# An attention and feed-forward kernel: TensorE turns the probabilities in the first two steps, two x buffers change roles, GpSimd scales and adds collected heads

## The chip, the cores and the metric

The kernel runs on one core of one Trainium2 chip. The time is the execution's time on the device in microseconds (us), as the median of several runs; smaller is better. One execution was recorded by the hardware profiler, and the rows quoted here come from that one. Engines in the rows: PE is TensorE's matmul, PEld its weight load, DVE is VectorE, ACT is ScalarE, POOL is GpSimd, SP is SyncE, which does nothing but issue DMAs; SPq and ACTq are DMA issues of SyncE and ScalarE. L642 is line 642 of the kernel.

## What is computed

For 16 batches of 256 tokens with 512 features: causal attention with 16 heads of 32, where the normalised x gives the queries and the context gives keys and values, added to x; then a gated feed-forward layer with 2048 hidden features, again on the normalised x, added to x.

```python
def reference(x, ctx, w_gate, w_up, w_down):
    q, k, v = heads(layernorm(x)), heads(ctx), heads(ctx)       # 16 heads of 32
    p = softmax(causal(q @ k.T * 32 ** -0.5))                    # 256 x 256 a head
    x = x + merge(p @ v)
    y = layernorm(x)
    return x + (silu(y @ w_gate.T) * (y @ w_up.T)) @ w_down.T
```

## The kernel before

Products must be more exact than one pass of TensorE, so operands are split into a high and a low part, and each large product is three matmuls (hi x hi, lo x hi, hi x lo).

The work is a pipeline of ten **steps**. In a step, attention runs over a pair of half-shifted batches (up to 32 heads), and feed-forward runs on the tokens that the step before attended. The first step (`FIRST`) has 16 heads and no feed-forward; it also loads all weights (24 pieces of 512 KB) and rounds them to their high parts. The second (`SECOND`) has 32 heads and feeds two token tiles of 128; it also makes the low parts of the weights on GpSimd (`gu_lo`, `dn_lo`) and stores them in DRAM. Six `MIDDLE` steps have 32 heads and feed four tiles; `LAST_HEADS` has 16 heads and four tiles, `LAST` two tiles and no heads.

A step is cut into 38 **ticks** of three parts. Each engine's program is written out by hand: it walks the same ticks and parts, and in each puts the instructions that belong there, with semaphore waits. So the order on an engine is fixed, and an instruction that waits holds up all that stands behind it on that engine. TensorE's products of the feed-forward are dealt evenly over the ticks (15 a tick with four tiles, 13 with two), and `ends` says in which part each gate, up or down sum is finished.

A head t goes like this:

- part 0 of tick t: TensorE makes the scores (L642; L636 in the first step, where the operands need not be stacked), DVE masks them, takes the row maximum and writes `probs` (L820).
- part 1: ScalarE takes the exponentials in place (L975) and the high half in fp16, `p_parts` (L1014).
- part 2: DVE makes the low half (L839).
- next tick: SP issues a DMA transpose of both halves into `pt`, one of three buffers (L501).
- part 1 of tick t + 3: TensorE multiplies `pt` with the values (L657, six matmuls), and DVE sums the parts and the row sum into `heads_out` (L849).
- After every fourth head DVE takes the reciprocal of the row sums (L856), scales the four heads (L858) and adds them to x (L866).

Every four ticks TensorE also turns a quarter of x and context (L615); ScalarE and DVE split it (L988, L828) into `split`, and SP and ScalarE issue twelve DMAs (L400) that stack the pieces for four heads; ScalarE's next split waits until they have landed. In the last ticks of a step the attended x is normalised (statistics L791, L809), turned (L671) and split for the feed-forward of the next step.

In the feed-forward, ScalarE takes the tanh of a finished gate sum (L1039), DVE multiplies (L873, which frees the gate bank, and L881), ScalarE makes the high half of h (L1043), GpSimd the low half (L1122), and DVE adds each down sum to x (L894).

The attended x stands in `x_att`. At the start of the next step SP copies it to `x_ffn` with a DMA of 1 MB within SBUF (`hand_over`, L482), and then, ahead of tick 2, loads the next x into `x_att` (`load_x`, L494). At the end of a step SP issues four stores and waits until they have landed:

```python
                for tile in step.fed:
                    sp.wait_ge(down_free, 2 + sums(i, groups - 1, tile, step) + 1)
                    sp.dma_start(target[:, tile - step.fed[0], :], fed_x(step)[:, tile, :]).then_inc(out_stored, 16)

                sp.wait_ge(out_stored, 16 * (tokens(i - 1, step.fed[-1]) + 1))
```

## Time and profile before

| what | value |
|---|---|
| median of 3 runs | 1440.74 us (1440.67 to 1442.99) |
| the profiled execution's own time | 1436.85 us |
| its span in the trace | 1434.9 us |
| busy in the span: TensorE, DVE, ScalarE, GpSimd | 92%, 67%, 41%, 23% |
| first step | 0 to 82.9 us |
| second step | 82.9 to 240.1 us |
| six middle steps | 240.1 to 1216.3 us |
| the last two steps | 1216.3 to 1434.9 us |

The span runs from the first to the last recorded event; some 2 us of the execution's time lie around it. Busy times are sums over an engine's instructions; a matmul's end is modelled, so neighbours overlap in the rows, and the distance between starts tells more than a duration. A wait for several semaphores is put down to the one that came last. The DMA share is the mean over the core's 16 DMA engines and can pass 1, as packets overlap.

### The profile page before, as it was taken

Reading aid. Unit: us, or ns where it says so; the run is one execution under the profiler, and the core shown is the slowest. Engines: PE = TensorE matmul, PEld = TensorE weight load, DVE = VectorE, ACT = ScalarE, POOL = GpSimd, SP = SyncE. Lnnn points to the kernel's source line nnn. Section 1 sums busy time; section 2 is a strip of 40 time slices with the busy share of each in tenths; the row PEclk is TensorE's granted clock in tenths of the full one; section 3 lists DMA queues with packets and bytes.
Section 4 is the critical chain, followed back from the end, with each engine's and each line's share of the span. In section 5 each row is a group of like instructions: output and inputs, shape, how many; then the busy total and the mean of one; then the engine's idle time right before and its main releaser. Section 6 shows DMA issues by size and latency. Waiting matters only on the chain.

```text
span 1434.9 us, 23005 instructions
## 1 busy us (share of the span) xinstructions
PE 1325.8 (92%) x7488; PEld 1077.9 (75%) x7488; DVE 957.2 (67%) x2604; ACT 592.2 (41%) x1229; POOL 328.5 (23%) x275
## 2 busy tenths in 40 slices
PE   5557768999999999999999999999989999999998
PEld 4456657777777777777777877777777877778898
DVE  5658885678757776677747786577757786563433
ACT  5534443444345442454345443444344542431111
POOL 1045542121212221122222211222121211211111
PEclk9999998999999999999999999999999999999999
DMA  8999996988679785987678685897668794862253
GB/s 284 251 276 270 274 265 194 236 174 202 150 200 213 167 195 152 240 180 184 174 184 208 163 205 151 223 199 184 159 199 213 159 214 140 213 149 103 88 206 132
DMA packets 311557, 278.91 MB, mean 194 GB/s; under 512 B 221840, under 2 KB 252560, under 8 KB 310544
## 3 DMA queue, kind: packets, MB, share of 16 engines
q1 hardware_dynamic: 283024, 241.25, 66.1%
q10 hardware_dynamic: 28416, 36.20, 9.8%
q8 instruction: 61, 1.00, 0.3%
q14 instruction: 56, 0.46, 0.1%
HBM read 150.99 MB, written 20.97 MB: 120 GB/s over the span
## 4 chain that ended last, share of the span: by engine, by line
PE 79%; DVE 6%; DMA 4%; issue 3%; SPq 3%; ACT 2%; ACTq 2%; POOL 1%; DVEq 0%
PE gate_ps L723 22%; PE down_ps L702 22%; PE up_ps L723 22%; PE pv_ps L657 4%; PE score_ps L642 3%; ACTq L400 2%; PE turn_ps L615 2%; DMA stacks<-split 2%; DMA pt<-p_parts 2%; SPq L400 1%; SPq L501 1%; ACT probs L975 1%; DVE x_ffn L894 1%; PE score_ps L636 1%; DMA x_in<-x_dram 1%
## 5 line engine op out<-in xcount | busy, mean ns | idle before, releaser
L1122 POOL TENSOR_TENSOR h_lo<-h_full,h_hi 128x512 fp32r<-128x512 f32 (+1 forms) x144 | 172.2, 1196 | 702.5 <-ACT h_hi L1043 702.4
L975 ACT ACTIVATE probs<-probs,neg_max 128x128 f32<-128x128 f32 (+1 forms) x512 | 210.6, 450 | 228.5 <-DVE neg_max L820 198.7
L723 PE MATMUL gate_ps<-yt_hi,gu_hi 128*128 128x512 f32 (+1 forms) x576 | 221.9, 385 | 17.8 <-DVE h_full L873 16.7
L1043 ACT ACTIVATE h_hi<-h_full 128x512 fp32r<-128x512 f32 (+1 forms) x144 | 84.2, 584 | 363.5 <-DVE h_full L881 359.1
L723 PE MATMUL gate_ps<-yt_hi,gu_lo 128*128 128x512 f32 (+1 forms) x576 | 222.4, 386 | 0.0
L839 DVE SCALAR_TENSOR_TENSOR p_parts<-probs,p_parts 128x384 f16<-128x384 f32 x256 | 165.0, 645 | 83.9 <-ACT p_parts L1014 81.6
L723 PE MATMUL up_ps<-yt_hi,gu_lo 128*128 128x512 f32 (+1 forms) x576 | 220.1, 382 | 0.0
L723 PE MATMUL gate_ps<-yt_lo,gu_hi 128*128 128x512 f32 (+1 forms) x576 | 217.7, 378 | 0.0
L723 PE MATMUL up_ps<-yt_hi,gu_hi 128*128 128x512 f32 (+1 forms) x576 | 214.6, 373 | 0.0
L723 PE MATMUL up_ps<-yt_lo,gu_hi 128*128 128x512 f32 (+1 forms) x576 | 214.1, 372 | 0.0
L820 DVE CUSTOM_DVE_ANT_0 probs<-score_ps,mask 128x128 f32<-128x128 f32 (+1 forms) x512 | 161.9, 353 | 67.6 <-PE score_ps L642 60.1
L702 PE MATMUL down_ps<-dn_hi,h_lo 128*128 128x512 f32 x498 | 201.2, 405 | 0.0
L702 PE MATMUL down_ps<-dn_hi,h_hi 128*128 128x512 f32 x498 | 199.9, 401 | 1.3 <-DVE x_ffn L894 0.7
L702 PE MATMUL down_ps<-dn_lo,h_hi 128*128 128x512 f32 x498 | 197.1, 396 | 0.0
L894 DVE TENSOR_TENSOR x_ffn<-x_ffn,down_ps 128x512 f32<-128x512 f32 x233 | 158.6, 682 | 48.6 <-PE down_ps L702 48.0
L873 DVE SCALAR_TENSOR_TENSOR h_full<-h_full,gate_ps 128x512 f32<-128x512 f32 (+1 forms) x144 | 90.0, 625 | 96.1 <-ACT h_full L1039 95.6
L657 PEld LDWEIGHTS pv_ps<-v_parts,pt 128*128 128x128 f16 x1536 | 79.9, 101 | 98.4 <-issue 79.9
L657 PE MATMUL pv_ps<-v_parts,pt 128*128 128x99 bf16 x1536 | 119.1, 216 | 32.5 <-issue 16.7
L723 PEld LDWEIGHTS gate_ps<-yt_hi,gu_hi 128*128 128x128 f32 x576 | 113.3, 197 | 37.6 <-DVE h_full L873 22.7
L1014 ACT ACTIVATE p_parts<-probs 128x384 f16<-128x384 f32 x256 | 134.2, 524 | 10.5 <-DMA pt<-p_parts 2.4
L849 DVE TENSOR_REDUCE heads_out<-pv_ps 128x66 f32<-128x198 f32 x256 | 92.1, 360 | 62.2 <-PE pv_ps L657 61.3
L723 PEld LDWEIGHTS gate_ps<-yt_lo,gu_hi 128*128 128x128 f32 x576 | 113.3, 197 | 15.7
(90 smaller groups left out, 1860.5 us busy)
## 6 DMA issues: line engine op xcount, KB each, us to landing
gu_lo<-gu_lo_dram SPq DMA_DIRECT2D x128, 512.0 KB, 4.5
dn_lo<-dn_lo_dram SPq DMA_DIRECT2D x64, 512.0 KB, 3.9
stacks<-split SPq DMA_DIRECT2D x360, 64.0 KB, 3.0
stacks<-split ACTq DMA_DIRECT2D x360, 64.0 KB, 3.6
x_in<-x_dram SPq DMA_DIRECT2D x16, 512.0 KB, 4.4
ctx_in<-ctx_dram SPq DMA_DIRECT2D x16, 512.0 KB, 5.7
gu_lo_dram<-gu_lo SPq DMA_DIRECT2D x16, 512.0 KB, 4.7
out_dram<-x_ffn SPq DMA_DIRECT2D x30, 256.0 KB, 4.4
```

Source lines behind the costliest of these rows:

```text
L657: mm = pe.matmul(pv_ps[:, tile * 3 * VP:(tile + 1) * 3 * VP], pt[:, heads(i, t) % PT, 3 * part + b], v_parts[:, keys, t % HEADS].rearrange ...
L702: mm = pe.matmul(down_bank(a, b, step)[:], (h_lo if term == 1 else h_hi)[:, hh, b * P:(b + 1) * P], dn_lo[:, dn_lo_buffer(i, a), hh] if te ...
L723: mm = pe.matmul((gate_ps, up_ps)[u][:, columns(step)], gu_lo[:, gu_lo_buffer(i, a), u, k] if term == 2 else gu_hi[:, a, u, k], (yt_lo if ...
L820: dve.tensor_tensor_reduce(probs[:, t % 2, lo:hi], score_ps[:, tile * 2 * P:tile * 2 * P + hi - lo], mask[:, m:], -SCALE, -NEG, ALU.add, A ...
L839: dve.scalar_tensor_tensor(out=p_parts[:, heads(i, t) % PT, 1, :], in0=probs[:, t % 2], scalar=P_SCALE, in1=p_parts[:, heads(i, t) % PT, 0 ...
L849: dve.tensor_reduce(heads_out[:, :, t % 4, :], pv_ps[:, 0:6 * VP].rearrange("p (q a v) -> p q v a", q=2, a=3), AX.X, ALU.add).then_inc(pv_ ...
L873: dve.scalar_tensor_tensor(out=hf, in0=hf, scalar=1.0, in1=gate_ps[:, columns(step)], op0=ALU.add, op1=ALU.mult).then_inc(gate_free, 1)
L894: dve.tensor_tensor(x, x, down_bank(k, tile, step)[:], ALU.add).then_inc(down_free, 1)
L975: act.activation(p, p, ACT.Exp, bias=neg_max[:, t % 2, tile:tile + 1], scale=-1.0).then_inc(exp_done, 1)
L1014: act.activation(p_parts[:, n % PT, 0, :], probs[:, t % 2], ACT.Copy, scale=P_SCALE).then_inc(p_hi_done, 1)
L1043: act.activation(h_hi[:, j % per, columns(step)], h_full[:, j % 2, columns(step)], ACT.Copy).then_inc(h_hi_done, 1)
L1122: pool.tensor_tensor(h_lo[:, j % per, columns(step)], h_full[:, j % 2, columns(step)], h_hi[:, j % per, columns(step)].bitcast(F32), ALU.s ...
```

## The change

1. **Probabilities.** In the first two steps (48 heads) TensorE turns the exponentials itself: three transposes of 128x128 in fp32 into the bank `pt_ps`, one tick after the head's scores (`LAG_T`), ahead of the values product of that part. ScalarE then takes the high half from `pt_ps`, and DVE the low half, both straight into `pt`. SP issues no transposes in these steps; from the third step on all is as before, with the counts of `pt_loaded` shifted.
2. **x buffers.** `x_att` and `x_ffn` become the two halves of `x_pairs`, which change roles from step to step (`attended`, `fed_x`). The copy `hand_over` goes, and DVE's wait for it. SP waits for the stores only at the very end. `load_x` moves from ahead of tick 2 to ahead of tick 3 and, from the third step on, waits for the stores of the step before.
3. **Collected heads.** `heads_out` and `quotient` get two buffers. DVE still takes the reciprocal; GpSimd scales and adds (`add_heads`), at part 1 of the tick in which the fourth head is collected. The last group of a step stays on DVE. The statistics of the first half of the attended x move from ticks 18, 19 and 20 to 21 and 22.

The diff, cut to its core:

```diff
 FILLS = H_PAIR // 4
-LAG_V = 3
+LAG_T, LAG_V = 1, 3
 PT = 3
...
-Y_STATS = {(18, 2): 0, (19, 2): 1, (34, 1): 2, (34, 2): 3}
-Y_MOMENTS = {(20, 0): 0, (34, 2): 1}
+Y_STATS = {(21, 0): 0, (21, 1): 1, (34, 1): 2, (34, 2): 3}
+Y_MOMENTS = {(22, 0): 0, (34, 2): 1}
 Y_RSTD = Y_MOMENTS
...
         h_full = sb("h_full", [P, 2, T_PAIR * P])
-        x_ffn = sb("x_ffn", [P, T_PAIR, dim])
-        x_att = sb("x_att", [P, T_PAIR, dim])
+        x_pairs = sb("x_pairs", [P, 2, T_PAIR, dim])
         x_in = sb("x_in", [P, 2, dim])
...
         v_rest = sb("v_rest", [P, 2, HEADS // 2, HD])
-        heads_out = sb("heads_out", [P, 2, 4, VP])
-        quotient = sb("quotient", [P, 2, 4])
+        heads_out = sb("heads_out", [P, 2, 2, 4, VP])
+        quotient = sb("quotient", [P, 2, 2, 4])
         y_in = sb("y_in", [P, dim])
...
+        first_dma = 2 * H_PAIR - HEADS
+        assert first_dma % PT == 0
+        def on_pe(step):
+            return step in (FIRST, SECOND)
         def turns(n):
-            return 16 * (n // PT + 1)
+            return 16 * ((n - first_dma) // PT + 1)
...
-        def fed_x(step):
-            return x_att if step is LAST else x_ffn
+        def attended(i):
+            return x_pairs[:, i % 2]
+        def fed_x(i):
+            return x_pairs[:, (i - 1) % 2]
...
                                  split[HD * j:HD * j + HD, parts, :].bitcast(F32)).then_inc(stack_loaded[g % 2][j], 16)
+        def ends_batch_last(step, g):
+            return g == step.heads[-1] // 4
+        def add_heads(engine, i, g):
+            n = fills(i, g)
+            values = heads_out[:, n % 2, :, :, 0:HD]
+            engine.wait_ge(quotient_done, n + 1)
+            if n:
+                engine.wait_ge(x_att_added, n)
+            engine.tensor_tensor(values, values, quotient[:, n % 2].unsqueeze(3).broadcast_to([P, 2, 4, HD]), ALU.mult
+                                 ).then_inc(heads_scaled, 1)
+            engine.wait_ge(x_att_loaded, 16 * i + 16)
+            engine.wait_ge(heads_scaled, n + 1)
+            xs = attended(i)[:, 2 * (g // 4):2 * (g // 4) + 2, (g % 4) * P:(g % 4 + 1) * P].rearrange(
+                "p q (h d) -> p q h d", h=4)
+            engine.tensor_tensor(xs, xs, values, ALU.add).then_inc(x_att_added, 1)
...
-            def hand_over(i, tiles):
-                sp.wait_ge(y_normed, tokens(i - 1, tiles[-1]) + 1)
-                sp.dma_start(x_ffn[:, tiles[0]:tiles[-1] + 1], x_att[:, tiles[0]:tiles[-1] + 1]).then_inc(x_ffn_loaded, 16)
             def load_x(i, step):
-                if not none(i):
-                    sp.wait_ge(x_ffn_loaded, 16 * i)
+                if i > 1:
+                    sp.wait_ge(out_stored, 16 * (tokens(i - 2, T_PAIR - 1) + 1))
                     sp.sem_inc(sp_passed, 1)
...
                     source = row(x_pair, i - 1)
-                sp.dma_start(x_att[:, tiles], source).then_inc(x_att_loaded, 16)
+                sp.dma_start(attended(i)[:, tiles], source).then_inc(x_att_loaded, 16)
...
             def attention(i, t, step):
-                if t - 1 in step.heads:
+                if t - 1 in step.heads and not on_pe(step):
                     turn_probs(i, t - 1)
...
                     sp.sem_inc(sp_passed, 1)
-                    sp.dma_start(target[:, tile - step.fed[0], :], fed_x(step)[:, tile, :]).then_inc(out_stored, 16)
-                sp.wait_ge(out_stored, 16 * (tokens(i - 1, step.fed[-1]) + 1))
-                sp.sem_inc(sp_passed, 1)
+                    sp.dma_start(target[:, tile - step.fed[0], :], fed_x(i)[:, tile, :]).then_inc(out_stored, 16)
+                if step is LAST:
+                    sp.wait_ge(out_stored, 16 * (tokens(i - 1, step.fed[-1]) + 1))
+                    sp.sem_inc(sp_passed, 1)
...
-            def run(i, step, before):
+            def run(i, step):
                 late = 1
-                if step is not LAST:
-                    hand_over(i, before.y_tiles)
                 for t in range(TICKS):
-                    if t == 2 and step is not LAST:
+                    if t == 3 and step is not LAST:
                         load_x(i, step)
...
+            def turn_probs(i, t):
+                n = heads(i, t)
+                pe.wait_ge(exp_done, 2 * n + 2)
+                if n:
+                    pe.wait_ge(p_lo_done, n)
+                for k in range(3):
+                    mm = pe.transpose(pt_ps[:, k * P:(k + 1) * P], probs[:, t % 2, k * P:(k + 1) * P], ident[:])
+                mm.then_inc(pt_done, 1)
             def values(i, t):
...
-                pe.wait_ge(pt_loaded[heads(i, t) % PT], turns(heads(i, t)))
+                n = heads(i, t)
+                if n < first_dma:
+                    pe.wait_ge(p_lo_done, n + 1)
+                else:
+                    pe.wait_ge(pt_loaded[n % PT], turns(n))
                 if not none(heads(i, t)):
...
                             turn_qk(i, fill_at(t, step))
+                        if part == 1 and on_pe(step) and t - LAG_T in step.heads:
+                            turn_probs(i, t - LAG_T)
                         if part == 1 and t - LAG_V in step.heads:
...
                     dve.wait_ge(turned, y_use(i, tile, step))
-                dve.tensor_scalar(y_in[:], x_att[:, tile, :], y_moments[:, tile, 0:1],
+                dve.tensor_scalar(y_in[:], attended(i)[:, tile, :], y_moments[:, tile, 0:1],
                                   y_rstd[:, tile:tile + 1], ALU.subtract, ALU.mult).then_inc(y_normed, 1)
...
                 dve.wait_ge(scores_done, heads(i, t) + 1)
-                if not none(heads(i, t) - 1):
-                    dve.wait_ge(p_lo_done, heads(i, t) - 1)
+                n = heads(i, t) - 2
+                if n >= first_dma:
+                    dve.wait_ge(p_lo_done, n + 1)
+                elif n >= 0:
+                    dve.wait_ge(pt_done, n + 1)
                 dve.sem_inc(dve_passed, 1)
...
                 dve.wait_ge(p_hi_done, heads(i, t) + 1)
+                n = heads(i, t)
+                if n < first_dma:
+                    dve.scalar_tensor_tensor(out=pt[:, n % PT, 3:6].rearrange("p a n -> p (a n)"), in0=pt_ps[:, 0:3 * P],
+                                             scalar=P_SCALE, in1=pt[:, n % PT, 0:3].rearrange("p a n -> p (a n)"),
+                                             op0=ALU.mult, op1=ALU.subtract).then_inc(p_lo_done, 1)
+                    return
                 dve.scalar_tensor_tensor(out=p_parts[:, heads(i, t) % PT, 1, :], in0=probs[:, t % 2], scalar=P_SCALE,
...
-            def collect_head(i, t):
+            def collect_head(i, t, step):
                 dve.wait_ge(pv_done, heads(i, t) + 1)
-                if t % 4 == 0 and not none(heads(i, t)):
-                    dve.wait_ge(x_att_added, fills(i, t // 4))
-                dve.tensor_reduce(heads_out[:, :, t % 4, :],
+                n = fills(i, t // 4)
+                if t % 4 == 0 and n >= 2:
+                    dve.wait_ge(x_att_added, n - 1)
+                dve.tensor_reduce(heads_out[:, n % 2, :, t % 4, :],
                                   pv_ps[:, 0:6 * VP].rearrange("p (q a v) -> p q v a", q=2, a=3),
...
                 dve.wait_ge(pv_reduced, heads(i, t) + 1)
-                dve.reciprocal(quotient[:], heads_out[:, :, :, HD]).then_inc(quotient_done, 1)
-                dve.wait_ge(quotient_done, fills(i, g) + 1)
-                dve.tensor_tensor(heads_out[:, :, :, 0:HD], heads_out[:, :, :, 0:HD],
-                                  quotient[:].unsqueeze(3).broadcast_to([P, 2, 4, HD]), ALU.mult
-                                  ).then_inc(heads_scaled, 1)
-                if g == 0 or none(fills(i, g)):
-                    dve.wait_ge(x_att_loaded, 16 * i + 16)
-                dve.wait_ge(heads_scaled, fills(i, g) + 1)
-                xs = x_att[:, 2 * (g // 4):2 * (g // 4) + 2, (g % 4) * P:(g % 4 + 1) * P].rearrange(
-                    "p q (h d) -> p q h d", h=4)
-                dve.tensor_tensor(xs, xs, heads_out[:, :, :, 0:HD], ALU.add).then_inc(x_att_added, 1)
+                dve.reciprocal(quotient[:, n % 2], heads_out[:, n % 2, :, :, HD]).then_inc(quotient_done, 1)
+                if ends_batch_last(step, g):
+                    add_heads(dve, i, g)
...
                 dve.wait_ge(down_done, n + 1)
-                if k == 0 and tile == step.fed[0] and step is not LAST:
-                    dve.wait_ge(x_ffn_loaded, 16 * i)
                 if k:
...
                     dve.wait_ge(down_free, 2 + n - len(step.fed) + 1)
-                x = fed_x(step)[:, tile, :]
+                x = fed_x(i)[:, tile, :]
                 dve.tensor_tensor(x, x, down_bank(k, tile, step)[:], ALU.add
...
                             split_qk_lo(i, fill_at(t, step))
-                        if part == 2 and t in step.heads:
-                            split_probs_lo(i, t)
+                        if part == 2 and t - (LAG_T if on_pe(step) else 0) in step.heads:
+                            split_probs_lo(i, t - (LAG_T if on_pe(step) else 0))
                         for j in gates_ended(t, part, step):
...
                         if part == 1 and t - LAG_V in step.heads:
-                            collect_head(i, t - LAG_V)
+                            collect_head(i, t - LAG_V, step)
                         if (t, part) in INPUT_STATS and INPUT_STATS[t, part][0] <= step.batches:
...
                 n = heads(i, t)
+                if n < first_dma:
+                    act.wait_ge(pt_done, n + 1)
+                    if n >= PT:
+                        act.wait_ge(pv_done, n - PT + 1)
+                    act.activation(pt[:, n % PT, 0:3].rearrange("p a n -> p (a n)"), pt_ps[:, 0:3 * P], ACT.Copy,
+                                   scale=P_SCALE).then_inc(p_hi_done, 1)
+                    return
                 act.wait_ge(exp_done, 2 * n + 2)
-                if n >= PT:
+                if n - PT >= first_dma:
...
                             split_qk_hi(i, fill_at(t, step))
+                        if part == 1 and on_pe(step) and t - LAG_T in step.heads:
+                            split_probs_hi(i, t - LAG_T)
                         if part == 1 and t in step.heads:
                             exponentials(i, t)
-                            split_probs_hi(i, t)
+                            if not on_pe(step):
+                                split_probs_hi(i, t)
                         if (t, part) in VALUES_1 and VALUES_1[t, part][0] <= step.batches:
...
                     for part in range(3):
+                        if part == 1 and t - LAG_V in step.heads and (t - LAG_V) % 4 == 3:
+                            if not ends_batch_last(step, (t - LAG_V) // 4):
+                                add_heads(pool, i, (t - LAG_V) // 4)
                         if (t, part) in VALUES_1 and VALUES_1[t, part][0] <= step.batches:
```

## Rows read from the trace of the kernel before

**Rows 1.** The page's busy tenths of TensorE in 40 equal slices.

```profile
PE   5557768999999999999999999999989999999998
```

**Rows 2.** Table by stage: stretch, length, busy PE, PEld, DVE, ACT, POOL, clock, DMA share, GB/s.

```profile
0.00:82.90 82.90, 44.15 (x227) 35.77 (x227) 48.76 (x149) 41.08 (x75) 16.00 (x23) 1.00 0.88 258
...
82.90:240.10 157.20, 113.83 (x785) 100.76 (x786) 117.43 (x304) 64.17 (x148) 76.85 (x50) 0.88 1.02 260
...
402.90:565.20 162.30, 158.28 (x883) 126.08 (x882) 114.98 (x322) 71.50 (x148) 33.44 (x28) 1.00 0.77 189
...
1363.20:1434.90 71.70, 68.13 (x480) 63.69 (x479) 25.07 (x49) 12.81 (x32) 11.75 (x16) 1.00 0.47 169
```

**Rows 3.** Chain of waits from 30 to 240 us, its shares by line.

```profile
by line: issue 15.7%; DMA stacks<-split 8.7%; SPq L400 7.0%; SPq L501 5.6%; ACT probs L975 5.1%; ACTq L400 4.1%; DMA pt<-p_parts 4.1%; PE down_ps L702 3.9%; DVE p_parts L839 3.7%; DVE heads_out L858 3.3%; DMA x_in<-x_dram 2.9%; DVE probs L8
```

**Rows 4.** Timeline of SP in the first step: start, duration, what.

```profile
17.36 20.87 SPq L501 DMA_TRANSPOSE pt<-p_parts  x8
```

**Rows 5.** Timeline of TensorE: transposes in the first step, and at a middle step's start.

```profile
81.69 0.63 PE L615 MATMUL turn_ps<-ident,x_in 128*128 128x128 f32 x2
...
82.11 0.63 PE L615 MATMUL turn_ps<-ident,ctx_in 128*128 128x128 f32 x2
...
239.52 0.38 PE L615 MATMUL turn_ps<-ident,x_in 128*128 128x128 f32 x2
...
239.74 0.38 PE L615 MATMUL turn_ps<-ident,ctx_in 128*128 128x128 f32 x2
```

**Rows 6.** Timelines of TensorE and DVE in the first step.

```profile
12.18 1.64 PE L636 MATMUL score_ps<-stacks 32*128 32x256 f32 x6 [1.49 <-DVE stacks L828]
...
41.50 1.62 PE L636 MATMUL score_ps<-stacks 32*128 32x256 f32 x6 [0.71 <-DVE neg_max L820]
...
62.19 1.62 PE L636 MATMUL score_ps<-stacks 32*128 32x256 f32 x6 [0.40 <-DVE neg_max L820]
...
73.02 0.36 DVE L849 TENSOR_REDUCE heads_out<-pv_ps 128x66 f32<-128x198 f32 x1 [2.08 <-PE pv_ps L657]
```

**Rows 7.** Fill issues in the second step; who waited there, and in a middle step.

```profile
L400 ACTq DMA_DIRECT2D stacks<-split x48: 607/620/1810, 87.0 to 212.3; - x48
...
  ACT split L988: 17.3, 6
...
  ACT split L988: 6.2, 3
```

**Rows 8.** DVE lines of the second step: ns min/median/max, first and last start.

```profile
L839 DVE SCALAR_TENSOR_TENSOR p_parts<-probs,p_parts x32: 539/559/2564, 84.6 to 218.0; 128x384 f16<-128x384 f32 x32
...
L858 DVE TENSOR_TENSOR heads_out<-heads_out,quotient x8: 426/972/2565, 109.5 to 227.0; 128x256 f32<-128x256 f32 x8
...
L820 DVE CUSTOM_DVE_ANT_0 probs<-score_ps,mask x64: 267/352/421, 82.7 to 215.6; 128x128 f32<-128x128 f32 x32, 128x256 f32<-128x256 f32 x32
```

**Rows 9.** Groups of GpSimd in the second step: busy us, mean ns, idle before.

```profile
L1128 POOL TENSOR_TENSOR gu_lo<-gu_raw,gu_hi 128x1024 fp32r<-128x1024 f32 x7 | 17.0, 2433 | 0.0
...
L1122 POOL TENSOR_TENSOR h_lo<-h_full,h_hi 128x256 fp32r<-128x256 f32 x16 | 12.3, 771 | 35.3 <-ACT h_hi L1043 35.2
```

**Rows 10.** Timelines at the start of the second middle step.

```profile
409.17 0.54 SPq L482 DMA_DIRECT2D x_ffn<-x_att  x1
...
409.64 3.79 ACTq L400 DMA_DIRECT2D stacks<-split  x3
...
416.62 0.50 PE L723 MATMUL gate_ps<-yt_hi,gu_hi 128*128 128x512 f32 x1 [1.84 <-DVE h_full L873]
```

**Rows 11.** TensorE's waits from 240 to 1216 us: total, times, longest.

```profile
PE gate_ps L723 <- DVE h_full L873: 10.3, 6, 2.4
...
PE pv_ps L657 <- DMA pt<-p_parts: 2.4, 2, 1.2
```

**Rows 12.** Timelines of GpSimd and TensorE in a middle step.

```profile
439.75 1.29 POOL L1122 TENSOR_TENSOR h_lo<-h_full,h_hi 128x512 fp32r<-128x512 f32 x1 [3.82 <-ACT h_hi L1043]
...
443.13 0.39 PE L702 MATMUL down_ps<-dn_hi,h_lo 128*128 128x512 f32 x1
```

17 lines of the change are left out of this document (9 added, 8 removed).

## The prediction

> **What bounds the kernel now.** I read the page first: TensorE is busy 92% of the span, but its first six slices show only 5 to 7 tenths [rows 1]. The table by stage makes that plain [rows 2]. A middle step takes 162.3 us with TensorE busy for 158.3: it is bound by TensorE. The first step (82.9 us) and the second (157.2) are not: TensorE is busy for 44 and 114 us there, while the DMA engines stand at 0.88 and 1.02 of full. A second step that feeds only half as many tokens should take far less than a middle one.
>
> Next the chain of waits over these two steps [rows 3]: it runs through issuing gaps, stack fills by DMA, SP's issues of fills (L400) and of transposes (L501), the landing of transposes and DVE's L839 and L858, with little of TensorE's large matmuls. SP's timeline shows eight transposes taking 20.9 us to be put out [rows 4]. So I cost the change in three places: the first step, the second, and the starts of the later ones.
>
> What one DMA transpose takes of the DMA engines follows from two rows of the table [rows 2]. The last step, which has none, spends 0.47 x 71.7 x 16 = 539 engine-us on 169 GB/s x 71.7 us = 12.1 MB, so 44.5 per MB. A middle step spends 0.77 x 162.3 x 16 = 2000 on 30.6 MB; 32 transposes of 197 KB are 6.3 MB of it, the other 24.3 MB cost 1082, which leaves 918, or 28.7 for each transpose: 1.8 us of all sixteen engines. The 48 that go are 1378 engine-us, 86 us of a full DMA system in 240 us.
>
> **First step.** Removed: 16 transposes from SP's queue and the DMA engines. Added on TensorE: 48 transposes of 128x128. They start 0.21 us apart where this step turns inputs, and 0.11 us apart once the matmuls run at the faster of their two rates [rows 5]: 0.64 or 0.33 us a head. Now heads follow each other every 2.93 us in the quiet stretch (score products at 12.18 and 41.50, ten intervals), and TensorE stood 0.71 for the mask ahead of the latter [rows 6]. That cover hides most of 0.64; I take 3.1 a head. The step's last score product began at 62.19; 15 intervals of 3.1 from 12.18 give 58.7. From there mask, exponentials, turn, the two halves and the values product take some 6.8 us to the last collected head, in place of 10.8 now (73.02 less 62.19), where a transpose lands late [rows 6]; from there to the step's end 9.9 as now. That is 75.4 instead of 82.9: **-7.5 us**. Bounds: -12 (2.8 a head, turns at the faster rate) and -2 (3.45, all 0.64 uncovered).
>
> **Second step.** The floors first.
> - DMA: 1.02 x 157.2 x 16 = 2565 engine-us, less 918 for transposes and 22 for the 0.5 MB hand-over: 1625, or 102 us.
> - TensorE at its faster rate: the last step has the same 480 products and takes 71.7 us; a middle step has twice this product work, so attention is about 162.3 - 143.4 = 19 us [rows 2]. That makes 91 now, and with 96 transposes at 0.11, 101.
> - ScalarE: 64.2 us busy [rows 2], 48 fill issues at 0.62 (29.8 us), and a wait for landed fills that is 17.3 us now and 6.2 in a middle step [rows 7]: 100 us, 3.13 a head.
> - DVE is busy for 117.4 us [rows 2], part of it standing. L839 takes 0.559 in the median and 2.564 at its longest, L858 0.426 at best and 2.565 at its longest, about as long as GpSimd's gu_lo subtraction; L820, which reads PSUM, never stretches [rows 8, 9]. With the change L839 reads PSUM, so I cost it at its median, and L858 and L866 leave DVE for seven groups of eight, 7 x 2 x 0.426 = 6.0 us of work: DVE falls under 111 us by all that its long ones cost.
> - GpSimd has 76.9 us and gets seven groups of two operations; the nearest row is h_lo on 128x256 at 0.77 [rows 9]. That is 10.8 us more, 88 in all, beside the others.
>
> No single floor decides; the order across engines does. From the first mask to the last, heads now follow each other every (215.6 - 0.2 - 82.7)/31 = 4.28 us [rows 8], with 0.2 between the two masks of a head. With the change, ScalarE waits in each tick for TensorE's turn before the high half, and TensorE waits for the exponentials ahead of the turn, with the rest of the tick's products queued behind it. I add one turn, 0.33, to ScalarE's 3.13 and take 3.45 us a head: nearer to ScalarE's row than to 4.28, because what stretches today's head (full DMA engines, SP's time for each transpose, DVE behind GpSimd) is what goes. The rest of the step, now 24.5 us, loses some of DVE's standing: 22. So 31 x 3.45 + 22 = 129: **-28 us**. Bounds: 3.0 a head and 20 give 113 (-44); 4.1 and 24 give 151 (-6).
>
> The Trainium skill bears on TensorE's share (TensorE: Matmul & The Clock Gate, Part 4: PE-mode transpose): about 275 ns for one transpose within a kernel. The rows agree for the duration of a single one (0.38 for two, less 0.11, is 0.27) but starts are 0.11 apart; by the page's figure 96 would take an estimated 26 us, TensorE's floor would be 117, still under 129.
>
> **Middle steps.** At the start of each, SP issues the stores, waits until they have landed, and only then copies x (1 MB, L482) and turns to the transposes. ScalarE's fill, issued just after the copy, takes 3.79 us for three where 1.9 is usual, its exponentials and tanh come late, and TensorE stands 1.84 us for the gate bank [rows 10]. Over the middle steps such stands are 10.3 us, and 2.4 at values products that wait for a transpose [rows 11]: 12.7 us. The change takes out the wait and the copy. But the 1 MB load of x moves: SP will reach it right after the second head's transpose, some three us earlier than now, and there it may meet ScalarE's next fill, in the copy's place. So I take two thirds: **-8 us**, with -16 (the step after and small stands included) and +6 (1 us new at each of six starts) as bounds.
>
> DVE gives up 14 operations of 0.426 a step (6.0 us), and GpSimd takes 14 of about 0.77 (10.8 us). Cover: in a middle step DVE is busy for 115 of 162 us and GpSimd for 33 [rows 2]. GpSimd's additions stand in its queue ahead of h_lo, for which TensorE waits in the down products. In a close case h_lo ends at 441.04 and is first used at 443.13 [rows 12]: 2.1 us of slack against 1.54 for a group, so I cost it at nothing; without that slack each meeting costs up to 1.5 us. The statistics of the first half move two ticks later, behind the addition that they need; they feed y only at tick 30, at no cost.
>
> Against moving work from DVE to GpSimd speaks the Trainium skill (Perfetto Trace Analysis, Optimizing Scalar/DVE Operations): the two share a read port, so it might not help. The stretched L858 agrees that they hold each other up. If each new GpSimd operation held one DVE operation for 0.77, that would be 10.8 us a step against the 6.0 saved; DVE at 115 + 5 of 162 would still not bind.
>
> **Sum.** 7.5 + 28 + 8 = 43.5 off the profiled execution's 1436.85 us (span 1434.9 and some 2 around it) is 1393.3. The runs' median, 1440.74, lies 3.9 above that execution; with the same offset I predict **1397 us**.
>
> **Rivals.**
> - *Smaller gain: stack fills keep the pace.* For it: the second step's chain goes through fills by DMA [rows 3], and ScalarE's split waits for them. Against: they land sooner as load falls [rows 7]. At 4.1 us a head (-6), with -4 in the first step and -4 later: 1427.
> - *Larger gain: TensorE sets the pace.* At 3.0 a head (-44), with -10 and -14: 1373. For it: TensorE's floor of 101 us. Against: ScalarE's 3.13.
> - *Slower: ScalarE's fill issues set TensorE's pace.* The turn stands in TensorE's queue behind the exponentials, these in ScalarE's behind the fill issues, and an issue can take 1.81 [rows 7]. If the six for each four heads cost that in place of 0.62, ScalarE needs 3.13 + 1.5 x 1.19 = 4.9 a head: 31 x 4.9 + 24 = 176, +19, against -4 in the first step and -2 later: 1454. It decides from 4.5 a head, an issue of about 1.53. Against: the median is 0.62 with the DMA at its fullest.
> - *It doesn't do what it says:* the x load takes the copy's place and the middle steps gain nothing: 1405, inside the range.
>
> **Chances.** Around my forecast (1378 to 1414): 0.60. Smaller gain: 0.18. Larger: 0.12. Slower: 0.08; no change has the remaining 0.02. The range takes in most of the two neighbours: 1367 to 1428. A measurement tells about 0.2% (3 us) from no change: faster 0.89, same 0.03, slower 0.08.
>
> **What would show it.** First gate product near 75 us; second step near 129 with a DMA share near 0.8; masks 3.45 apart; L839's successor at 0.56 without a long tail; no gate stand of 2 us at step starts, or one beside the x load; no TensorE stand for h_lo. I am wrong if ScalarE's issues stay slow, if TensorE stands at its new turns, or if the middle steps lengthen through GpSimd.

## The result, and the profile after

| what | before | changed |
|---|---|---|
| median | 1441.87 us (1440.67 to 1444.93) | 1380.99 us (1380.41 to 1381.94) |
| ratio, 95% interval | 1 | 0.9575 (0.9558 to 0.9593) |
| the profiled execution's own time | 1436.85 us | 1380.88 us |
| its span | 1434.9 us | 1379.0 us |

The change saves 60.9 us in the medians (four runs of each kernel) and 56.0 in the profiled executions. The forecast was 1397 us: the sign and the range hold, but the time lies 16 us below the forecast, and the gain lies elsewhere.

The page's busy tenths of TensorE after the change, against [rows 1]:

```profile
PE   6878879999999999999999999999999999999998
```

The first six slices are still below the others, at 6 to 8 tenths where they were at 5 to 7. The table by stage (columns as in [rows 2]) says where the time went. Steps are counted here from one first gate product to the next; counted so, the second step took 157.0 us before.

```profile
0.00:79.46 79.46, 55.61 (x275) 45.80 (x275) 48.72 (x143) 39.00 (x75) 22.75 (x29) 1.00 0.69 241
79.46:211.85 132.39, 111.43 (x880) 102.76 (x881) 94.62 (x290) 58.67 (x148) 82.36 (x63) 0.96 0.78 251
...
370.25:528.65 158.40, 157.37 (x884) 126.11 (x882) 111.40 (x307) 71.59 (x148) 43.38 (x42) 1.00 0.76 186
1307.08:1378.98 71.90, 68.30 (x481) 63.86 (x479) 25.09 (x49) 12.82 (x32) 11.76 (x16) 1.00 0.49 169
```

The first step is shorter by 3.4 us, the second by 24.6, and a middle step takes 158.4 in place of 162.2. The same view with the seven steps between the second and the last in one stretch, before the change:

```profile
239.88:1363.03 1123.15, 1099.74 (x6001) 877.70 (x6000) 766.19 (x2105) 474.15 (x975) 223.89 (x187) 0.99 0.74 182
```

and after it:

```profile
211.85:1307.08 1095.23, 1088.00 (x6002) 872.51 (x6000) 737.66 (x2015) 473.76 (x975) 289.15 (x277) 1.00 0.73 180
```

That is 27.9 us, half of the gain, where the forecast had 8. Two things went there: stands of TensorE, and a low clock behind them. TensorE's waits in these seven steps before the change (total, times, longest):

```profile
PE gate_ps L723 <- DVE h_full L873: 12.4, 7, 2.4
PE pt_ps L671 <- DVE y_in L809: 5.2, 6, 0.9
...
PE pv_ps L657 <- issue: 2.2, 2, 1.3
PE down_ps L702 <- DVE x_ffn L894: 0.7, 1, 0.7
```

and after it:

```profile
PE pt_ps L708 <- DVE y_in L848: 5.6, 6, 0.9
PE gate_ps L760 <- DVE h_full L914: 0.7, 1, 0.7
```

Apart from the y turns, 12.4, 2.2 and 0.7 us, and the 2.4 at values products that [rows 11] has, are 17.7 us of standing, and 0.7 is left. And TensorE's busy time in the two stage rows fell by 11.7 us (1099.74 to 1088.00) for the same 6000 matmuls. The table over short stretches shows why, around the stand at the start of the step that begins at 564.98 us, before the change:

```profile
576.80:579.06 2.26, 0.15 (x1) 0.00 (x0) 1.12 (x2) 1.63 (x4) 0.99 (x1) 1.00 1.03 212
579.06:582.47 3.41, 3.23 (x12) 2.43 (x13) 1.83 (x8) 2.06 (x5) 1.43 (x2) 0.50 0.96 254
582.47:586.00 3.53, 3.53 (x24) 2.86 (x24) 1.61 (x6) 0.91 (x2) 1.14 (x1) 1.00 1.20 241
```

TensorE stood for 2.3 us, then had half its clock (1.2 in place of 2.4 GHz) for 3.41 us: 12 matmuls there, 24 in the next 3.53 us. Five such stretches lie in the seven steps before the change, 17.06 us together, and none after it. At half rate they cost half their length, 8.5 us; TensorE was busy almost throughout them. With the 17.0 us of standing that is 25.5 of the 27.9.

### The profile page after: what moved, and what is told of

It is laid out like the page before. It is cut to its first block, busy times and chain, and to the rows that moved or that the text cites. A ratio compares the mean times of both kernels' runs of the same rounds, so it can differ in the third digit from the quotient of the medians.

```text
span 1379.0 us, 23336 instructions
## 1 busy us (share of the span) xinstructions
PE 1323.3 (96%) x7632; PEld 1084.9 (79%) x7632; DVE 906.1 (66%) x2494; ACT 584.3 (42%) x1229; POOL 406.0 (29%) x385
## 4 chain that ended last, share of the span: by engine, by line
PE 84%; DVE 5%; DMA 3%; issue 3%; POOL 2%; ACTq 1%; ACT 1%; SPq 0%; DVEq 0%; POOLq 0%
PE up_ps L760 24%; PE down_ps L739 23%; PE gate_ps L760 23%; PE pv_ps L694 5%; PE score_ps L665 4%; PE turn_ps L638 2%; DMA stacks<-split 2%; PE score_ps L659 1%; ACTq L410 1%; PE pt_ps L676 1%; POOL gu_lo L1177 1%; DVE x_pairs L932 1%; DMA x_in<-x_dram 1%; DVE y_in L848 1%; DVE x_in L822 0%
## 5 line engine op out<-in xcount | busy, mean ns | idle before, releaser
L932 DVE TENSOR_TENSOR x_pairs<-x_pairs,down_ps 128x512 f32<-128x512 f32 x249 | 170.0, 684 | 78.5 <-PE down_ps L739 77.7
L760 PE MATMUL gate_ps<-yt_hi,gu_lo 128*128 128x512 f32 (+1 forms) x576 | 218.2, 379 | 0.0
L760 PE MATMUL gate_ps<-yt_hi,gu_hi 128*128 128x512 f32 (+1 forms) x576 | 215.9, 375 | 1.8 <-POOL gu_lo L1177 0.7
L760 PE MATMUL gate_ps<-yt_lo,gu_hi 128*128 128x512 f32 (+1 forms) x576 | 213.5, 371 | 0.0
L887 DVE SCALAR_TENSOR_TENSOR p_parts<-probs,p_parts 128x384 f16<-128x384 f32 x208 | 129.0, 620 | 53.2 <-ACT p_parts L1060 50.9
L694 PEld LDWEIGHTS pv_ps<-v_parts,pt 128*128 128x128 f16 x1536 | 82.9, 101 | 59.5 <-issue 58.2
L760 PEld LDWEIGHTS gate_ps<-yt_hi,gu_hi 128*128 128x128 f32 x576 | 109.6, 190 | 18.5 <-DVE h_full L914 5.3
L760 PEld LDWEIGHTS up_ps<-yt_lo,gu_hi 128*128 128x128 f32 x576 | 109.5, 190 | 16.7
L760 PEld LDWEIGHTS gate_ps<-yt_lo,gu_hi 128*128 128x128 f32 x576 | 109.4, 190 | 15.4
L760 PEld LDWEIGHTS gate_ps<-yt_hi,gu_lo 128*128 128x128 f32 x576 | 109.3, 190 | 15.5
```

Source lines behind the costliest of these rows:

```text
L694: mm = pe.matmul(pv_ps[:, tile * 3 * VP:(tile + 1) * 3 * VP], pt[:, heads(i, t) % PT, 3 * part + b], v_parts[:, keys, t % HEADS].rearrange ...
L760: mm = pe.matmul((gate_ps, up_ps)[u][:, columns(step)], gu_lo[:, gu_lo_buffer(i, a), u, k] if term == 2 else gu_hi[:, a, u, k], (yt_lo if ...
L887: dve.scalar_tensor_tensor(out=p_parts[:, heads(i, t) % PT, 1, :], in0=probs[:, t % 2], scalar=P_SCALE, in1=p_parts[:, heads(i, t) % PT, 0 ...
L932: dve.tensor_tensor(x, x, down_bank(k, tile, step)[:], ALU.add).then_inc(down_free, 1)
```

## The experiments

Twelve kernels were run. Steps are from the table by stage of each one's profile; "clock" is the mean granted clock of the second step, "at full clock" that step's length times it; "later" is the seven steps from the third to the one before the last. "At full clock" takes a low stretch as if TensorE alone had set the pace in it, so it may price the clock too high. The last column is the ratio to the kernel before on the same chip with its 95% interval. Times of kernels run on different chips are compared through it.

| kernel | first | second | clock | at full clock | later | ratio |
|---|---|---|---|---|---|---|
| before | 82.9 | 157.0 | 0.88 | 138.2 | 1123.2 | 1 |
| changed | 79.5 | 132.4 | 0.96 | 127.1 | 1095.2 | 0.9575 (0.9558 to 0.9593) |
| e1 turns only | 82.3 | 141.7 | 0.93 | 131.8 | 1122.8 | 0.9845 (0.9805 to 0.9884) |
| e2 x roles only | 83.7 | 157.9 | 0.88 | 139.0 | 1099.0 | 0.9807 (0.9772 to 0.9841) |
| e3 GpSimd adds only | 86.0 | 157.3 | 0.86 | 135.2 | 1124.6 | 0.9984 (0.9963 to 1.0006) |
| e4 gu_lo after y | 76.9 | 137.6 | 0.94 | 129.3 | 1095.2 | 0.9576 (0.9544 to 0.9608) |
| e5 store wait back | 79.3 | 129.3 | 0.97 | 125.4 | 1102.6 | 0.9640 (0.9594 to 0.9686) |
| e6 copy back | 79.4 | 127.3 | 0.99 | 126.0 | 1095.6 | 0.9602 (0.9552 to 0.9652) |
| e7 y first, dn_lo late | 77.0 | 134.6 | 0.94 | 126.5 | 1094.9 | 0.9578 (0.9535 to 0.9622) |
| e8 fills on SP | 79.6 | 133.3 | 0.95 | 126.6 | 1096.7 | 0.9590 (0.9548 to 0.9633) |
| e9 wait and copy back | 79.5 | 134.7 | 0.94 | 126.6 | 1113.7 | 0.9723 (0.9703 to 0.9743) |
| e10 turns and adds | 79.5 | 145.1 | 0.88 | 127.7 | 1120.0 | 0.9780 (0.9757 to 0.9803) |
| e11 x early | 76.9 | 135.3 | 0.96 | 129.8 | 1095.4 | 0.9554 (0.9532 to 0.9576) |
| e12 x early, tail | 76.9 | 132.8 | 0.96 | 127.4 | 1095.3 | 0.9559 (0.9538 to 0.9580) |

### The three parts alone (e1, e2, e3)

e1 leaves SP's copy, the store wait and VectorE's additions as they were, and has the turns:

```diff
+                        if part == 1 and on_pe(step) and t - LAG_T in step.heads:
+                            turn_probs(i, t - LAG_T)
```

> The kernel before with the first part alone: TensorE turns the probabilities of the first two steps; the copy of x, the wait for the stores and VectorE's additions stay. The changed kernel's profile has the first step at 79.5 us (before 82.9), the second at 132.4 (157.0) and the seven steps after them 28.0 us shorter together. Theory A (the later steps gained by the missing wait and copy of x): the first two steps shorten by 24 to 28 us, the later ones by under 2: -26 us in all. Theory B (the second step gained by VectorE's relief through GpSimd): the first two shorten by under 15 us: -15 or less. Theory C (the full DMA engines and SP's queue of the second step were also what made the later steps stand): -40 or more.

Measured: 21 us less than before. The first two steps shorten by 15.9 us, the later ones by 0.4, and TensorE's gate stands stay in them. Neither theory's size for the first two steps holds (24 to 28, or under 15); that the later steps gain nothing from the turns does.

e2 has only the x buffers changed:

```diff
-                if step is not LAST:
-                    hand_over(i, before.y_tiles)
...
-                sp.wait_ge(out_stored, 16 * (tokens(i - 1, step.fed[-1]) + 1))
-                sp.sem_inc(sp_passed, 1)
+                if step is LAST:
+                    sp.wait_ge(out_stored, 16 * (tokens(i - 1, step.fed[-1]) + 1))
+                    sp.sem_inc(sp_passed, 1)
```

> The kernel before with the second part alone: the two x buffers change roles, so SP neither copies x at a step's start nor waits there until the stores have landed; transposes by DMA and VectorE's additions stay. Theory A (ScalarE's fill behind the copy makes TensorE stand at each start, and the low clock that follows such a stand is lost too): the seven later steps shorten by 24 to 28 us, no clock of 0.5 in them, no gate stand near 2 us; first two steps within 2 us of before: -27 us in all. Theory B (VectorE had too much to do, and GpSimd's additions cured that): gate stands of 1.5 to 2.5 us remain, the later steps shorten by under 8 us. My recorded forecast for this place: -8.

Measured: theory A. The later steps lose 24.2 of the 27.9 us. TensorE's waits in them, in this kernel:

```profile
PE pt_ps L667 <- DVE y_in L805: 5.1, 6, 0.9
PE gate_ps L719 <- DVE h_full L869: 2.0, 4, 0.7
```

The longest gate stand is 0.7 us, and the stage rows have the clock at 1.00. VectorE's additions were still its own here, so its relief isn't what the later steps needed.

e3 has GpSimd's additions alone:

```diff
+                        if part == 1 and t - LAG_V in step.heads and (t - LAG_V) % 4 == 3:
+                            if not ends_batch_last(step, (t - LAG_V) // 4):
+                                add_heads(pool, i, (t - LAG_V) // 4)
```

> The kernel before with the third part alone: GpSimd scales and adds seven groups of eight on two buffers; transposes by DMA and the copy of x stay. Theory A: within 3 us of before (the stands at the starts remain at 2 us with the clock behind them). Theory B (relief of VectorE is what the later steps gained): the later steps shorten by 20 us or more. Rival D (GpSimd's additions hold VectorE up through shared access, in the first two steps above all): slower by 3 to 10 us.

Measured: no change in the total, as in theory A, with 3.1 us more in the first step, which is rival D's sign. Together the three ratios multiply to 0.964; the change has 0.9575. So some 9 us seem to come only from parts in company; the intervals, taken together, leave some 8 us either way.

### Which parts need each other (e10)

> The kernel before with the first and third part together, without the changed x buffers. Alone, the turns gave the first two steps -15.9 us and GpSimd's additions +3.4; the three parts together gave them -28.0. Theory I (the additions' relief of VectorE counts only once the transposes by DMA are gone): first two steps together 208 to 214 us, later steps at 162 to 163.5 with their gate stands: -27 to -33 us in all. Theory J (the rest came from the x buffers, whose load now comes a head later): first two steps 220 to 226: -14 to -20 us.

Measured: 0.9780, where the product of e1 and e3 is 0.9829. That is 7 us of the 9, about as much as the intervals allow by chance; 0.9780 times e2's 0.9807 is 0.9591, within the interval of the whole change. The first step tells more. The turns alone shorten it by 0.6 us and the additions alone lengthen it by 3.1, but both together shorten it by 3.4, to the 79.5 of the whole change; the five profiles with this same first step lie between 79.3 and 79.5. So there the turns and the additions help each other, by 5.9 us. One place is seen in the timelines: in e1 VectorE scales and adds four heads (61.5 to 62.4 us) ahead of its reading of the turn bank, and TensorE stands 1.20 us for that bank; in e10 GpSimd does this, and TensorE stands 0.24. Why the additions alone cost 3.1 stays open. The second step of this execution, 145.1 us, alone speaks for theory J, but it had the clock at 0.88:

```profile
79.48:224.54 145.06, 121.25 (x880) 111.18 (x881) 94.23 (x290) 58.85 (x148) 82.22 (x63) 0.88 0.73 232
```

At full clock it is 127.7 us, beside 127.1 for the whole change and 131.8 for e1. The total decides: the medians fall by 30.5 us, within theory I's -27 to -33 and outside J's -14 to -20.

### The store wait and the copy (e5, e6, e9)

```diff
# e5 and e9: at the end of every step again
-                if step is LAST:
-                    sp.wait_ge(out_stored, ...)
+                sp.wait_ge(out_stored, ...)
# e6 and e9: at the start of the middle steps and the one after
+                sp.wait_ge(y_normed, tokens(i - 1, T_PAIR - 1) + 1)
+                sp.dma_start(x_spare, fed_x(i)).then_inc(x_spare_stored, 16)
```

> The changed kernel with the wait for the stores put back at the end of every step, without a copy of x. Theory W (SP standing for the stores holds its own fills and so the step's first heads): gate stands of 1.5 to 2.5 us return at most of the six starts from the second middle step on, the clock falls behind some of them, later steps +3 to +4 us each: +20 us against the changed kernel. Theory K (the 1 MB copy, which fills the queues ahead of ScalarE's fill, was the cause): ScalarE's fill stays near 1.9 us for three, steps within 1 us: +0 to +4 us.

> The changed kernel with a 1 MB copy of x at the start of every middle step and of the one after, to a place in DRAM that nobody reads, and without the wait for the stores; VectorE's first addition of a step waits for the copy as it did before. Theory K (the copy): ScalarE's fill beside it takes 3 to 4 us for three again, gate stands near 2 us return, +3 to +4 us a step: +20 us against the changed kernel. Theory W (the wait): ScalarE's fill stays below 2.5 us, no gate stand over 1 us: +0 to +4 us. If both are needed, both runs stay under +5.

> The changed kernel with both put back: at the end of each step SP waits for the stores, and then copies 1 MB of x (to a place in DRAM that nobody reads). Alone, the wait left the later steps near 159.2 to 160.2 us and the copy near 158.6 to 159.1, with ScalarE's fill at 1.92 us for three in both; before, the copy was put out 6.4 us into a step, 0.5 us ahead of ScalarE's fill, which took 3.79. Theory M (neither alone: the wait moves the copy beside ScalarE's fill): ScalarE's fill takes 3 to 4 us again, gate stands of 1.5 to 2.5 us return with a low clock behind some of them, later steps 161.5 to 163: +18 to +28 us against the changed kernel. Theory N (what cost the time before was the place that the copy wrote to, or something else that changed with the buffers): later steps 159 to 160.5: under +12.

Measured: the wait alone costs the later steps 7.4 us, most of it in the first of them (162.5); the copy alone costs 0.4. Both together cost 18.4. Theories W and K both fall, and M stands. With the wait alone it is values products that wait for SP's transposes, with no gate stand above 0.2 us:

```profile
PE pv_ps L693 <- DMA pt<-p_parts: 6.1, 6, 2.3
```

What the wait and the copy do together, the timeline at the start of the second middle step shows. In e6 the copy goes out 2.4 us into the step, and ScalarE's fill 4.35 us after it:

```profile
367.55 0.95 SPq L512 DMA_DIRECT2D x_spare<-x_pairs  x1
...
371.90 1.92 ACTq L412 DMA_DIRECT2D stacks<-split  x3
```

In e9 the wait moves the copy to 0.5 us ahead of that fill, as it was before the change [rows 10]:

```profile
382.72 0.33 SPq L512 DMA_DIRECT2D x_spare<-x_pairs  x1
...
383.27 3.75 ACTq L412 DMA_DIRECT2D stacks<-split  x3
```

The fill takes 3.75 us in place of 1.92 (e5, with the wait and no copy, has 1.92 too). This copy goes to DRAM and the old one went to another buffer in SBUF, beside which the fill took 3.79 [rows 10]; so the place it writes to isn't what counts (theory N). ScalarE's exponentials and tanh stand behind it, and TensorE's stands are back:

```profile
PE gate_ps L768 <- DVE h_full L922: 11.8, 7, 2.1
PE pt_ps L716 <- DVE y_in L856: 5.8, 6, 1.1
PE pv_ps L702 <- DMA pt<-p_parts: 4.8, 5, 1.4
```

That is nearly as much standing as before the change (16.6 us beside 17.7). What e9 doesn't bring back is the low clock: one stretch of 3.41 us in these steps, where there were five. Half of the four that lack is 6.8 us, most of the 9.5 by which e9's later steps stay under the old time. The stands differ: before the change, the clock fell beside the three stands of 2.0 to 2.4 us and beside two pairs, 0.8 and 1.3 us (2 us apart) and 1.3 and 0.9 (1.6 apart), and not after 1.7 or 1.8; in e9 it fell after the one of 2.06, and not after any of the others, of 1.94 and less. But e1 has stands of 2.3 and 2.8 us without it, so the length of a stand alone doesn't decide; what does stays open.

### The first step's tail (e4) and the queue behind it (e7, e11, e12)

```diff
                             pool.wait_ge(w_hi_done[1], pieces // 2)
+                            pool.wait_ge(y_normed, 2)
                             weights_gu_lo(0)
```

> The changed kernel, but at the end of the first step GpSimd's gu_lo subtractions wait until VectorE has normalised both y tiles. In the changed kernel VectorE's first y_in took 2.55 us beside GpSimd's gu_lo, before the change 0.55 us with GpSimd still waiting for a load. Theory A (the two engines hold each other up): that y_in takes about 0.55 us, the first step ends near 77.5 instead of 79.5: -2 us against the changed kernel. Rival E: gu_lo now comes too late for the first gate products, TensorE stands for it by 0.5 to 2 us, and nothing is gained.

The timelines of GpSimd and VectorE at the end of the first step, changed kernel:

```profile
71.77 2.34 POOL L1177 TENSOR_TENSOR gu_lo<-gu_raw,gu_hi 128x1024 fp32r<-128x1024 f32 x1
...
71.84 2.55 DVE L848 TENSOR_SCALAR y_in<-x_pairs,y_moments,y_rstd 128x512 f32<-128x512 f32 x1 [0.81 <-POOL y_rstd L1151]
```

kernel before, where GpSimd still waited for a load:

```profile
77.26 0.55 DVE L809 TENSOR_SCALAR y_in<-x_att,y_moments,y_rstd 128x512 f32<-128x512 f32 x1 [0.80 <-POOL y_rstd L1102]
...
77.54 2.46 POOL L1128 TENSOR_TENSOR gu_lo<-gu_raw,gu_hi 128x1024 fp32r<-128x1024 f32 x1 [0.32 <-DMA gu_raw<-gu_dram]
```

and e4:

```profile
71.85 0.55 DVE L848 TENSOR_SCALAR y_in<-x_pairs,y_moments,y_rstd 128x512 f32<-128x512 f32 x1 [0.81 <-POOL y_rstd L1151]
```

Theory A holds for the first step: 0.55 us, and it ends 2.6 us earlier. The Trainium skill (SBUF — State Buffer, SBUF: two separate sides) has the port pair that GpSimd shares with some VectorE instructions as an exclusive lock that the first to start holds for its whole instruction; the rows agree: GpSimd starts 0.07 us ahead, and y_in ends 0.28 us after it. But the total doesn't move, because the second step takes 5.2 us more. The chain of waits in e4:

```profile
79.09 2.37 POOL dn_lo L1182
...
84.67 5.93 DMA stacks<-split
```

SP's storing of this dn_lo stands ahead of its fills, so they land at 90.6, and TensorE's scores wait for them. So e7 also moves that store behind the first fills, and e11 in addition the x load to the end of the first step:

```diff
-            keep_dn_lo(0)
-            load_dn(1)
...
+                    if t == 3 and step is SECOND:
+                        keep_dn_lo(0)
+                        load_dn(1)
```

> The changed kernel with GpSimd's gu_lo held until both y tiles are normalised (as in the run before it), and with SP's storing of the first dn_lo moved from ahead of the second step's first fills to behind them. In the run before, the first step ended 2.6 us earlier (76.9 us), but the second took 137.6 instead of 132.4: SP stood for GpSimd's dn_lo until 81.4 us and put its fills out behind that, and their landing at 90.6 held TensorE's scores. Theory A (that queue gave the gain back): first step 76.9, second 130 to 133: -3 to -5 us against the changed kernel. Rival F (the second step is set by something that doesn't depend on these fills): second step again 136 to 138, no gain.

> The kernel of the run before last but one (gu_lo held until both y tiles are normalised, the first dn_lo stored behind the second step's first fills), and in addition the second step's 1 MB x load put out at the end of the first step in place of the fourth head. There the fills put out at 92.6 us landed 11.7 us later, behind that load and dn_lo's store and load on SP's queue, and TensorE stood 6.9 us for the scores. Theory A (what lies ahead of a fill on its queue holds it): that stand falls below 3 us, second step 125 to 131 in place of 134.6 (changed kernel 132.4), first step 77.0: first two steps together 202 to 208 instead of 211.9: -4 to -10 us against the changed kernel. Rival (the second step's order across engines sets it, whatever the fills): 132 to 135, no gain beyond -2.

Measured, e7: 134.6, between theory A's and rival F's. The store and the load of dn now went out together with those of gu and the x load, some 3 MB from 87.3 us on, ahead of the fills of 92.6 us; the chain has one's landing:

```profile
93.93 11.74 DMA stacks<-split
```

e11 takes that away (TensorE's longest stand for a fill is 2.3 us, from 6.9), but its second step is 135.3: the rival. e12 fills the stand for y_in at the step's end with products:

```diff
+            if tiles == SECOND.fed and n >= 442:
+                n -= 442
+                return (34, min(n // 7, 2)) if n < 22 else (35, (n - 22) // 8)
```

> The kernel of the run ahead of this one, and the second step's last 38 products, which follow at 13 a head, are put into the stretch from the 34th head slot to the point ahead of TensorE's turn of the third y tile, where TensorE stood 4.2 us for VectorE's y_in and then worked off 16 products. Theory A (those products hide in the stand): the stand falls below 2 us, the low clock behind it goes, the second step shortens by 3 to 5 us more. Rival (VectorE's additions of these products come ahead of its statistics and delay y_in by as much): within 1 us.

The second step is 2.5 us shorter than in e11, between theory A's 3 to 5 and the rival's 1. The 4.2-us stand for y_in is gone, but a new one is there (TensorE's waits, 190 to 210 us):

```profile
PE down_ps L743 <- ACT h_hi L1093: 3.4, 1, 3.4
```

e11 and e12 have the lowest ratios, but their intervals overlap the change's by about half: no version tried is shown to beat it.

### What sets the second step's pace (e8)

```diff
                 fill_from(sp, i, g, 0)
+                if i < 2:
+                    fill_from(sp, i, g, 2)
```

(and the fourth part of each fill likewise; ScalarE's two are left out in these steps)

> The changed kernel with the stack fills of the first two steps that ScalarE issues (48 in the second step, about 0.62 us each) issued by SP instead, behind SP's own. Theory S (ScalarE sets the pace of a head in the second step, as the recorded forecast has it: 3.13 of 3.45 us): heads come down from 3.52 to 2.7 to 3.2 us apart, second step 112 to 124 instead of 132.4: -8 to -20 us. Rival G (SP's fills then land later and TensorE's scores and ScalarE's next split wait for them): second step 135 to 145: +3 to +12. Rival T (neither sets the pace, the chain across engines does): within 3 us.

Measured: 133.3 us, or 126.6 at full clock, against 132.4 and 127.1: rival T. With some 30 us of issuing taken off ScalarE's queue the step doesn't move, so ScalarE's 3.13 us a head doesn't set the pace.

## Why the prediction was right or wrong

Against the forecast of 1397 us: the first step gained 4.1 us less, the second 3.4 less, the later steps 19.9 more, and the 3.9 between the median and the profiled execution before didn't carry over (1380.99 against 1380.88). Together these are 16.3, for 16.2 us between forecast and result. That the sum came this near is partly luck: two places gave 7.5 us too little and one gave 19.9 too much, which lies beyond the bound that I had set for it.

One row was misread: the 20.9 us for eight transposes [rows 4] run from the first one's start to the last one's end, with SP's waits for heads. One takes SP 1.21 to 1.33 us to put out, the eight 9.8. No term of the sum rests on it, but "SP's time for each transpose" weighs less than I made it.

**First step, -7.5 forecast, -3.4 measured.** The 3.1 us a head held: the last score product began at 58.82 (forecast 58.7). The two terms behind it were too small: from there to the last collect 8.7 us (forecast 6.8), of which TensorE stood 1.6 at a turn until VectorE had read the one bank that the turns share, and from there to the end 11.9 (forecast 9.9 "as now"). (The clock column reads 1.00 for the first step, but three turns take 0.90 us in it and 0.49 at 83.57 us, in the second: the column doesn't tell the first step's rate.) Of the second term, e4 shows GpSimd's collision with y_in: before, GpSimd waited 0.32 us more for the raw weights and so came 0.28 us behind y_in; with them landed it starts 0.07 us ahead. So "as now" failed: the price of such a meeting was known, that a faster load would bring one about was not seen.

**Second step, -28 forecast, -24.6 measured**, inside the bounds. The masks:

```profile
L862 DVE CUSTOM_DVE_ANT_0 probs<-score_ps,mask x64: 273/351/425, 79.3 to 188.7; 128x128 f32<-128x128 f32 x32, 128x256 f32<-128x256 f32 x32
```

(188.7 - 0.2 - 79.3)/31 is 3.52 us a head for 3.45, and the DMA share is 0.78 as forecast. VectorE's low half from PSUM, L839's successor, has lost its tail as forecast (0.55, at most 0.56, from [rows 8]):

```profile
L883 DVE SCALAR_TENSOR_TENSOR pt<-pt_ps,pt x32: 511/548/558, 84.6 to 194.2; 128x384 f16<-128x384 f32 x32
```

TensorE's stands at its new turns, named as a sign against the forecast, came to 7.0 us in this step, at 7 turns. A single turn takes 273 ns in the median, which agrees with the some 275 ns of the Trainium skill (TensorE: Matmul & The Clock Gate, Part 4: PE-mode transpose):

```profile
L676 PE MATMUL pt_ps<-ident,probs x144: 270/273/474, 15.8 to 191.3; 128*128 128x128 f32 x144
```

But the working behind 3.45 fails: it added one turn to ScalarE's 3.13, and e8 shows that ScalarE's issues don't count. And it left out the clock, which stood in [rows 2] at 0.88. Before, 12% of 157.0 us is 18.8 us; after, 4% of 132.4 is 5.3. So by this price 13.5 of the 24.6 us are clock and 11.1 are work. It is an estimate, as TensorE also stood in those stretches: half of its busy time in them (31.5 us before, 8.1 after) gives 11.7 us in place of 13.5, and no run changes the clock alone. For the changed kernel's step the price fits: the same second step runs in four kernels (changed, e5, e6, e9) and took 127.3 to 134.7 us; times their clock, 125.4 to 127.1. The Trainium skill (TensorE: Matmul & The Clock Gate, Terms) prices throttled time in the same way, at its length times the clock that is missing. That 24.6 us came near to 28 is luck as far as the clock goes. What paces a head at 3.52 stays open: TensorE was busy for 111.4 of the 132.4 us and stood for 20.8, at eight kinds of waits, the 7.0 at the turns being the largest.

**Middle steps, -8 forecast, -27.9 measured, beyond the bound of -16.** The place and the mechanism were right (e2, e9: the wait moves the copy beside ScalarE's fill), the size was not:
- "I take two thirds" expected the x load in the copy's place. It isn't: it is put out during ScalarE's last fill issue of that moment, and that one takes its usual 0.61 us:

```profile
381.68 0.39 SPq L518 DMA_DIRECT2D x_pairs<-x_dram  x1
...
381.32 0.61 ACTq L410 DMA_DIRECT2D stacks<-split  x1
```

- 12.7 us of stands over six steps [rows 11] left out the step after them (2.1) and two smaller kinds (2.9): 17.7, which the bound of -16 had meant to include.
- The low clock behind the stands, 8.5 us, wasn't in the sum at all; a row around one stand would have shown it.

The additions' "costs nothing" held in the later steps: TensorE's waits there have no stand for h_lo, and e2's 1099.0 falls to 1095.2 with the other parts. Medians of the two operations on GpSimd are 0.62 and 0.82 us, for 0.77 forecast. In the first two steps the relief of VectorE, which I sized at 6 us of work, does count together with the turns, 0.978 in e10 against 0.9845 in e1; alone it doesn't show in the total, 0.9984 in e3. The Trainium skill (Perfetto Trace Analysis, Optimizing Scalar/DVE Operations) says that moving work between these two engines might not help: e3 is such a case, e10 isn't.

**Rivals.** The larger gain came nearest to the time (1373), for another reason: its second step at 3.0 a head didn't come, and its -14 for the later steps was half of what they gave. The smaller gain, at 1427, is out by the time, and e11 took most of TensorE's stand for a fill away without shortening the step. The slower one through ScalarE's issues is out by the time and by e8. The x load in the copy's place is out by the row above.

## What to carry to other kernels

A stand of TensorE costs its length and, where the granted clock falls with it and TensorE is busy from then on, half of the low stretch as well (8.5 us beside 17.0 here): look up the clock row around each stand before summing, and compare runs of a stalling step by length times clock. Ask of each wait on a DMA queue not only how long it is but where it moves the transfer behind it; here the wait and the copy were cheap one by one and cost 18 us together. Ask also what GpSimd will run beside a VectorE operation that others wait for: here a load that landed sooner started GpSimd 0.07 us ahead of y_in, and 0.55 us became 2.55.

## What was not expected of the hardware

- At five of seven step starts before the change TensorE had half its clock for 3.41 us, beside single stands of 2.0 to 2.4 us or two shorter ones within 2 us, and in one case ran 12 matmuls where 24 ran next.
- A 1 MB copy put out on SP's queue 0.5 us ahead made three fill issues on ScalarE's queue take 3.75 us in place of 1.92; 4.35 us ahead it did nothing.
- Behind some 3 MB put out on SP's queue in 5.3 us, a fill on that queue landed 11.7 us after its issue (e7); the median of SP's fills in the changed kernel is 2.7.
